# Two adjacency tiles scaled between search rounds, and two score loops on a ring of two banks, in a four-layer graph network

**Profile.** One profiled execution on the slowest core, in us unless ns is written; L12 is line 12 of the kernel. 1 busy time (PEld: TensorE's weight loads), 2 busy tenths in 40 slices (PEclk: granted clock), 3 DMA queues, 4 the chain that ended last, 5 costly groups with the idle time before them and its releaser, 6 DMA issues.

```text
span 1181.0 us, 14131 instructions
## 1 busy us (share of the span) xinstructions
PE 948.8 (80%) x4873; PEld 782.4 (66%) x4873; DVE 756.2 (64%) x1288; ACT 512.4 (43%) x886; POOL 37.6 (3%) x101
## 2 busy tenths in 40 slices
PE   4998899957999779996789498979798047966883
PEld 3788788856899778996668347867543024555773
DVE  4653455453566436774479993323599999996994
ACT  4104744264233332334568814423588851022332
POOL 0000000000010000000130000000100000000000
PEclk9999999978999899997999798989989569996997
DMA  9000000000000000001114200001112001000001
GB/s 344 19 1 1 21 1 1 1 1 1 1 0 0 19 1 1 1 0 47 50 49 138 84 0 1 1 18 45 41 49 73 1 0 50 0 1 1 1 0 48
DMA packets 42896, 32.69 MB, mean 28 GB/s; under 512 B 3218, under 2 KB 40796, under 8 KB 42844
## 3 DMA queue, kind: packets, MB, share of 16 engines
q1 hardware_dynamic: 42844, 32.02, 8.7%
HBM read 30.63 MB, written 1.39 MB: 27 GB/s over the span
## 4 chain that ended last, share of the span: by engine, by line
DVE 17%; PE 17%; issue 13%; ACT 6%; ACTq 0%; DVEq 0%; POOL 0%
PE out L791 6%; ACT u_rows_a L590 4%; DVE run L1386 3%; PE scores L822 2%; DVE e_strip L1502 2%; PE scores L907 2%; DVE tmp L1377 2%; DVE small L1285 2%; DVE is_tie L1455 1%; DVE e_strip L1506 1%; DVE kept_tile L1377 1%; PE turned_ps L925 1%; PE scores L832 1%; PE turned_ps L832 1%; PE scores L701 1%
## 5 line engine op out<-in xcount | busy, mean ns | idle before, releaser
L590 ACT ACTIVATE u_rows_a<-e_rows,small 128x1354 f32<-128x1354 f32 x104 | 146.6, 1411 | 20.1 <-DVE small L1324 20.1
L762 PE MATMUL out<-feat,adj_t 128*128 128x256 f32 (+1 forms) x484 | 109.2, 384 | 1.5 <-DVE x_rows L1100 1.5
L791 PE MATMUL out<-h_rows,adj_strip 128*128 128x256 f32 x484 | 109.5, 383 | 0.0
L762 PEld LDWEIGHTS out<-feat,adj_t 128*128 128x128 f32 x484 | 92.6, 192 | 16.1 <-DVE x_rows L1100 1.9
L791 PEld LDWEIGHTS out<-h_rows,adj_strip 128*128 128x128 f32 x484 | 91.9, 193 | 11.9
L907 PE MATMUL scores<-feat_fb,adj_strip 128*128 128x512 f32 x154 | 73.5, 636 | 18.6 <-ACT feat_fb L615 15.1
L484 ACT ACTIVATE y_rows<-scores,small 128x1354 f32<-128x1354 f32 x22 | 30.7, 1393 | 128.9 <-DVE small L1237 128.9
L1330 DVE SCALAR_TENSOR_TENSOR tmp<-e_rows,small 128x1354 f32<-128x1354 f32 x52 | 84.5, 1625 | 0.0
L691 PE MATMUL turned_ps<-ident,tmp 128*128 128x128 f32 x132 | 30.6, 329 | 55.4 <-ACT tmp L425 38.3
L907 PEld LDWEIGHTS scores<-feat_fb,adj_strip 128*128 128x128 f32 x154 | 31.5, 207 | 57.9 <-issue 38.6
L1237 DVE TENSOR_REDUCE small<-scores 128x1354 f32 (+1 forms) x22 | 34.5, 1569 | 45.7 <-PE scores L802 45.7
(11 more groups left out here) (330 smaller groups left out, 2214.0 us busy)
## 6 DMA issues: line engine op xcount, KB each, us to landing
adj_strip<-in_adjT SPq DMA_DIRECT2D x22, 704.0 KB, 4.7
adj_t<-in_adjT SPq DMA_DIRECT2D x11, 704.0 KB, 13.0
u_weights<-in_L_gnn_U SPq DMA_DIRECT2D x8, 256.0 KB, 5.2
x_rows<-in_x SPq DMA_DIRECT2D x2, 512.0 KB, 4.1
tmp<-in_L_gnn_W_stack SPq DMA_DIRECT2D x2, 512.0 KB, 4.4
out_rows<-y_rows SPq DMA_DIRECT2D x2, 512.0 KB
tmp<-in_L_gnn_U SPq DMA_DIRECT2D x2, 256.0 KB, 2.9
x_rows<-in_x SPq DMA_DIRECT2D x1, 384.0 KB, 6.5
```

Source lines behind the costliest of these rows:

```text
L590: act.activation(out2[:, (k % 2) * N:(k % 2 + 1) * N], E[:, t, :], [ACT.Relu, ACT.Sign][k % 2], bias=nudged[:, t:t + 1], accum_out=[relu_s ...
L762: ins = pe.matmul(bank[:, 0:n], AT[:, j, cols(t)], features[:, j, 0:n], start=(j == 0), stop=(j == NT - 1))
L791: ins = pe.matmul(OUT[b][:, 0:D], ADJ[:, b, j, :], H[:, j, :], start=(j == 0), stop=(j == NT - 1))
```

**Starting point.**

| | us |
|---|---|
| median of three runs | 1182.63 (1181.18 to 1183.73) |
| the profiled execution, its time | 1182.82 |
| the profiled execution, its span | 1181.0 |
| PE busy | 948.8 (80% of the span) |
| DVE busy | 756.2 (64%) |
| ACT busy | 512.4 (43%) |
| POOL busy | 37.6 (3%) |

**Reference program.**

```python
Wh, Ws = split(x @ W)
a = softmax(Wh @ Ws.T, axis=-1) * adj
x = leaky_relu(a @ Wh + x)
```

```python
logits = (Xa @ W1) @ W2 @ (Xa @ W3).T
# keep the largest entries of a row until their softmax sums to 0.9
A = softmax(where(keep, logits, -inf))
Xf = Rf @ Xf;  Xb = Rb @ Xb;  Xa = A @ Xa
Z = Z + Xf @ U1[s] + Xb @ U2[s] + Xa @ U3[s]
```

**Modification.** In L2 the scores alternate between SC and TP, and each tile's transposed strip goes back into the bank that its scores came from, once the exponential has been taken; scores(t) then waits for `masked` of tile t-2. In A0 and A1 the weights are doubled into the 64 columns that held zeros, so that the queries stand on partitions 0 to 63 and again on 64 to 127; POOL stacks the high part of the first over the low part of the second in one buffer (`aq_hi_lo`), and PE needs two matmuls per chunk instead of three (the product lo x lo comes in with it). In A1 ACT scales tiles 2 and 3 between the sixth and the seventh search round; PE transposes tile 2 and gathers tiles 7 and 8 into the banks that these free. ACT's order behind the search becomes copy(t), scale(t+2), out(t); PE's turn(t+1), project(t), gather(t+7); flag 0 is summed behind tile 5's result and flag 1 behind the last.

```diff
+T_AMID = 6
...
-            AQH = sb("aq_hi", [P, 2, P], F32R, scope)
-            AQL = sb("aq_lo", [P, 2, P], F32R, scope)
+            AQ = sb("aq_hi_lo", [P, 2, P], F32R, scope)
...
             def q_a(s0):
-                return stage_q(s0, 1, TQH, TQL, lambda b: AQH[:, b:b + 1, :], lambda b: AQL[:, b:b + 1, :])
+
+                def step(t, b):
+                    wait(pool, scored, s0 + t - 1)
+                    pool.tensor_copy(AQ[0:64, b:b + 1, :], TQH[0:64, 0:1, cols(t)])
+                    pool.tensor_copy(AQ[64:P, b:b + 1, :], TQL[64:P, 0:1, cols(t)]).then_inc(q_staged, 1)
+                return step
...
-                    act.activation(expt[b][:, 0:N], SC[:, 0:N], ACT.Exp, bias=nmax[:, bass.ds(t, 1)],
+                    act.activation(expt[b][:, 0:N], [SC, TP][b][:, 0:N], ACT.Exp, bias=nmax[:, bass.ds(t, 1)],
...
-            def coarse(name):
-
+            def coarse(name, first=0, last=None):
+
+                last = COARSE_BITS[name] if last is None else last
...
-                with act.Fori(0, COARSE_BITS[name], 1) as i:
+                with act.Fori(first, last, 1) as i:
...
             pipeline(act, (0, exp_a(SCO["A1"])))
-            coarse("A1")
-            finish_t(T_FIRST, NT)
+            coarse("A1", 0, T_AMID)
+            scale_t(T_FIRST)
+            scale_t(T_FIRST + 1)
+            coarse("A1", T_AMID)
+            act.wait_ge(act_step, sum(COARSE_BITS.values()) * 2 * ACT_TILES)
+            for t in range(T_FIRST, NT):
+                copy_t(t)
+                if t + 2 < NT:
+                    scale_t(t + 2)
+                out_t(t)
...
-            def scores_l2(s0):
+            def scores_l2(s0, m0):
                 def step(t, b):
                     wait(pe, q_staged, s0 + t + 1)
-                    wait(pe, exped, s0 + t)
+                    wait(pe, masked, m0 + t - 1)
...
-                                ins = pe.matmul(SC[:, c:c + n], q[:, b, k, :], k2[:, KB + k, c:c + n],
+                                ins = pe.matmul([SC, TP][b][:, c:c + n], q[:, b, k, :], k2[:, KB + k, c:c + n],
...
-            def turn_l2(s0, m0):
+            def turn_l2(s0):
                 def step(t, b):
                     wait(pe, exped, s0 + t + 1)
-                    wait(pe, masked, m0 + t)
                     for j in range(NT):
-                        ins = pe.transpose(TP[:, j * P:(j + 1) * P], expt[b][:, j * P:(j + 1) * P], ident[:, :])
+                        ins = pe.transpose([SC, TP][b][:, j * P:(j + 1) * P], expt[b][:, j * P:(j + 1) * P], ident[:, :])
...
                     for c, n in CHUNKS:
-                        for m, (q, k2) in enumerate([(AQH, TQH), (AQL, TQH), (AQH, TQL)]):
-                            ins = pe.matmul([SC, TP][b][:, c:c + n], q[:, b, :], k2[:, 1, c:c + n], start=(m == 0),
-                                            stop=(m == 2))
+                        pe.matmul([SC, TP][b][:, c:c + n], AQ[:, b, :], TQH[:, 1, c:c + n], start=True, stop=False)
+                        ins = pe.matmul([SC, TP][b][:, c:c + n], AQ[:, b, :], TQL[:, 1, c:c + n], start=False,
+                                        stop=True)
...
                     turn_t(T_FIRST)
+                    for t in range(T_FIRST + T_BANKS, T_FIRST + T_BANKS + 2):
+                        gather_t(t)
                     for t in range(T_FIRST, NT):
-                        if t + T_BANKS < NT:
-                            gather_t(t + T_BANKS)
                         if t + 1 < NT:
                             turn_t(t + 1)
                         project_t(t)
-                        if t == T_FIRST + 1:
+                        if t + T_BANKS + 2 < NT:
+                            gather_t(t + T_BANKS + 2)
+                        if t == T_FIRST + 3:
                             pe.wait_ge(t_done, t + 1)
                             raised(name, 0)
-                        if t == NT - 3:
-                            pe.wait_ge(t_done, t + 1)
-                            raised(name, 1)
                     pe.wait_ge(t_done, NT)
+                    raised(name, 1)
...
-                    dve.tensor_tensor(strip, TPS, AT[:, :, cols(t)], ALU.mult).then_inc(masked, 1)
+                    dve.tensor_tensor(strip, turned_a[b], AT[:, :, cols(t)], ALU.mult).then_inc(masked, 1)
...
-            dve.memset(raw[:, :, 64:128], 0.0)
-            dve.memset(raw[:, :, 192:256], 0.0).then_inc(raw_ready, 1)
+            dve.tensor_copy(raw[:, :, 64:128], W12[:, :, :])
+            dve.tensor_copy(raw[:, :, 192:256], raw[:, :, 128:192]).then_inc(raw_ready, 1)

```

More of the change, by code:

```diff
@@ L894, in _ @@
                 pe.wait_ge(proj_hi, PJ[name] + NT)
-                pipeline(pe, (0, scores_l2(SCO[name])), (1, turn_l2(SCO[name], MSK[name])), (2, gather(name, one)))
+                pipeline(pe, (0, scores_l2(SCO[name], MSK[name])), (1, turn_l2(SCO[name])), (2, gather(name, one)))
             def gather_s(t):
```

5 lines of the change are left out of this document (4 added, 1 removed).

**Predicted.** Bounds: PE in steady L2, bank round trips in the score loops, a 10.06 us tie-loop wait in A1's tail. Sum: -5.5 - 5.0 + 0.1 - 2.2 - 2.2 + 0 - 5.9 = -20.7, giving 1162.1 us, range 1157 to 1169.

**Outcome.** The kernel now needs 1.7% less time.

The changed kernel takes 1161.81 us, the median of four runs (1161.47 to 1163.73), beside 1183.06 (1181.18 to 1183.73) for the kernel before: a ratio of 0.9826, 95% interval 0.9809 to 0.9843, or 18.6 to 22.6 us less. The forecast was 1162.1, in a range of 1157 to 1169. The profiled execution has a span of 1159.6, 21.4 less than before.

A forecast was written before the change was run, and what follows sets the result against it.

The forecast's parts named there:

- Terms 1 and 2: Starts of L2a and L2b: third scores wait for a mask, not an exponential; -5.5 and -5.0 us.
- Term 3: Doubled weights ahead of A0: two DVE memsets become two copies; +0.1 us, range 0 to +0.3.
- Terms 4 and 5: Score loops of A0 and A1: shorter round trips give 3.5 us, half clock takes 1.3; -2.2 each.
- (a): Score loops of A0 and A1 stay at the lower clock, each 1.9 longer: 1170.3 us; chance 0.09.
- Term 6: Scales amid A1's search fit ACT's 1.81 us pause before the seventh round; 0, range 0 to +0.3.
- Term 7: A1's chain behind the search: 10.06 us tie wait gone, flag 0 4.2 later; -5.9, range -5.2 to -7.4.
- (b): PE at lower clock over two gathers adds 10 us before flag 0; tail gains nothing: 1168.0; chance 0.08.
- (c): L2's starts gain nothing because `masked` comes no sooner than `exped` did: 1172.6 us; chance 0.05.
- (d): Slower: lo x lo changes rounding, so A0 takes the second look too: 1223 us or more; chance 0.03.

The follow-up runs named there:

- warm: flag0_tile4 plus transposes nobody reads in PE's pause ahead of the first scores of L2a, L2b, A0 and A1: 1155.13 us.
- ring_only: The kernel before with the L2 part of the change alone (two score banks, wait for the mask): 1174.79 us.
- flag0_tile4: The changed kernel with flag 0 summed one tile sooner, behind tile 4's result instead of tile 5's: 1157.39 us.
- scales_more: The changed kernel with two more ACT copies, read by nobody, behind the two scales amid the search: 1165.05 us.
- warm_loops: warm plus transposes nobody reads ahead of L2a's and L2b's third scores and in the pauses of A0's and A1's score loops: 1151.50 us.
- stack_only: The kernel before with the two-matmul score products of A0 and A1 and the doubled weights alone: 1177.20 us.
- scales_behind2: The changed kernel with tiles 2 and 3 scaled behind the search, flag 0 behind tile 3's result and ahead of gather 10: 1163.59 us.
- flag1_last: The kernel before with flag 1 alone moved behind the whole chain instead of behind tile 8's result: 1182.49 us.

**Why the prediction was right, point by point.**

**What bounds the kernel.** Right in each stage: the steady L2 loops are unchanged with PE full, the score loops gained by the round trip, and the tail by the wait at the tie tile.

**Terms 1 and 2, the starts of L2.** The mechanism held to the pause (0.86 and 1.81 against 0.9 and 1.8). L2a reached the good end of its range, 23.13 instead of 29.54, since neither pause brought the clock down (nor did they in any of the six kernels with this order and no added transposes; in warm it fell behind the same two). L2b is the term that was mis-sized, -3.88 for -5.0: the working took the kernel before's end of the first scores, 438.25, as given. There the clock rose after a little over half of the first tile, in the change not before its last chunk (428.57 to 435.05, 6.5 instead of 5.3). The same pair of matmuls of that tile, before and after:

```profile
436.24 0.63 PE L802 MATMUL scores<-whs_t_hi,q_lo 128*128 128x512 f32 x2
```

```profile
432.12 1.05 PE L819 MATMUL scores<-whs_t_hi,q_lo 128*128 128x512 f32 x2
```

No edit touches this tile or the pause of 3.2 us ahead of it. In ring_only and flag0_tile4 it was as slow and the start as long (22.43 and 22.41); in scales_more it took 5.3 again, and the start 21.28, just the forecast's 5.0 less than before. So the course of the clock made most of the miss, and not the wait. With the clock at 1.00 throughout, in warm_loops, the start is 19.60. Together the two starts gave -10.3 for -10.5.

**Term 3.** +0.09 for +0.1, though so small a number can't be told from the 0.3 by which other stretches that nobody touched differ.

**Terms 4 and 5, the score loops.** -3.06 and -2.84 for -2.2 each. The round trip shrank as worked out, 5.60 to 4.99, and the full-clock gain of 3.5 was cut by stretches at half, by a half to two thirds of a microsecond and not 1.3. The allowance was of the right kind: in stack_only the A0 loop gained 2.0, and the mean over the traces is 2.5. In the working for a loop that stays at half the clock, 1.84 stands for nine matmuls for which its own pitches give 1.90; this makes rival (a) 0.3 us per loop too dear, and the forecast doesn't use it.

**Term 6.** Nothing, as said: the asking for flag 0 comes 143.20 after the gathers begin, 143.18 before. scales_more shows that it is the cover that makes it so: the two copies beyond it were paid.

**Term 7.** -10.02 at the tie tile for -10.06, and +3.16 at flag 0 for +4.2, -6.9 for -5.9. The forecast had taken a half-clock stretch for likely behind the mid-search gathers; these ended at 945.1, 2.29 ahead of the next transposes, and the clock stayed up. In scales_more, with 3.66, it fell, for 1.7. The order before and the order after differ in several places here, and the prediction named the trailing tiles as the cause without telling which edit brings them forward: by scales_behind2 the order does that, by flag1_last flag 1's place alone doesn't.

**The sum.** The forecast was -20.7. The stretches with an edit in them make -22.9 in the trace: more than forecast by 0.9 at L2a's start, 1.5 in the loops and 1.0 in the tail, less by 1.1 at L2b's. The others make +1.5, of which +2.30 is the head, and together they are the -21.4. That the median fell within 0.3 of the forecast is thus partly luck.

**Rivals.** (a) came in part: after the change the score loops have a mean clock of 0.86 and 0.85 where it was 0.95 and 0.93, yet a third fewer matmuls more than paid for it. The Trainium skill's "TensorE: Matmul & The Clock Gate", section "A second HAM failure mode: psum-queue depth-cycling", describes this going up and down; the traces agree with it in kind (in A0 6.70 us at 0.50, then 20.30 at 1.00; in A1 the clock falls a second time, in the seventh tile's scores). In the change it cost under 1 us per loop; the longest loop of the other traces (32.75) still took less than before. (b) came as 3.16 of the 10. (c) didn't: PE waits 1.8 and 2.1 for the mask instead of 6.7 and 5.5 for exponentials. (d) didn't: A0 needed no second look.

**What to carry to other kernels.**

Cut both traces at points that an edit can't move, and give each term its stretch: sums that fit can hide errors that cancel, and here a stretch ahead of every edit differed by 2.30 us, as much as a score loop was forecast to gain. Where one engine's queue serves another at fixed points (a flag, a row), ask at each point who waits for whom and how much is in hand; moving the point by one tile was worth 3 us, moving it ahead of one gather 11, and moving the last flag alone nothing. Where work is taken from TensorE in a loop that it doesn't bound, reckon with the lower clock in its longer pauses, and look whether filling one pause only moves the fall of the clock to the next one.
